# Six of 392 gather units fetched row by row by the sync engine, beside the ring

### What does this kernel compute?

```python
x = x + gnn(layernorm(x), W1, b1, W2, b2, edge_index = [src, dst])
#   gnn: agg[s] = sum over edges (s, d) of x[d];  mean = agg / max(count, 1)
#        return x @ W1.T + b1 + mean @ W2.T + b2
x = x + ffn(layernorm(x), ...)
#   ffn: scores = x @ Wg.T + bg; the best 2 of 8 experts, softmax of their scores
#        sum of weight * (relu(x @ W1[e].T + b1[e]) @ W2[e].T + b2[e])
```

### What does the change do?

Two more row buffers are added behind the ring of eight. Unit 56 of groups 0 and 1, and units 54 and 108 of groups 2 and 3, are no longer gathered by GpSimd, which passes over them. Their row numbers are turned into one row by TensorE and kept by VectorE as a list; the sync engine loads them 16 at a time into registers and issues one transfer of 1 KB for each of the 256 rows, spread over the units before (1536 transfers in all). The table of buffer offsets sends the segments of these units to the new buffers. The arena grows by 2100 words a partition, and the scratch for dynamic DMAs is set to 8192.

```diff
--- before.py
+++ after.py
@@ -44,6 +44,22 @@
 SEG0 = [sum(SEGS[:g]) for g in range(NG + 1)]
 RUN = SEGS[0:NG - 1] + [UNITS[NG - 1] + NT - 1]
 ALL = SEG0[NG - 1] + RUN[NG - 1]
+ALONE = [(56,), (56,), (54, 108), (54, 108)]
+ROWS_EACH = HALVES * P
+ALONE_UNITS = [UNIT0[g] + k for g in range(NG) for k in ALONE[g]]
+BUFFERS = 2
+
+
+def alone_before(g):
+
+    return sum(len(a) for a in ALONE[:g])
+
+
+def gathered_into(v):
+
+    return sum(1 for u in range(v % RU, v + 1, RU) if u not in ALONE_UNITS)
+
+
 CHMAX, UMAX, SMAX = max(CH), max(UNITS), max(SEGS)
 
 COUNTS = 1023
@@ -242,7 +258,7 @@
         gate_w = sb("gate_w", [P, DK, E])
         gate_b = sb("gate_b", [P, E])
 
-        ROOM = 23100
+        ROOM = 25200
         arena = sb("arena", [P, ROOM])
         room = [0]
 
@@ -256,8 +272,10 @@
         def take16(n):
             return take(-(-n // 2), F16)[:, 0:n]
 
-        rows_flat = take(RU * HALVES * W)
+        rows_flat = take((RU + BUFFERS) * HALVES * W)
         rows = rows_flat.rearrange("p (r h w) -> p r h w", h=HALVES, w=W)
+        row_list = [take(2 * ROWS_EACH, I32) for _ in range(2)]
+        row_col = take(2 * HALVES)
         free_from = room[0]
         val1 = take(EC)
         blk2 = take16(2 * EC).rearrange("p (c r) -> p c r", r=2)
@@ -294,7 +312,7 @@
         until = [take(UMAX, I32) for _ in range(2)]
         unit, low, high, picked = (take(SMAX) for _ in range(4))
         lane_of = arena[:, room[0]:room[0] + HALVES * SMAX].rearrange("p (k h) -> p k h", h=HALVES)
-        unit_i, slot_t = take(SMAX, I32), take(SMAX, I32)
+        unit_i, slot_t, apart_t = (take(SMAX, I32) for _ in range(3))
         lane1 = take(CHMAX)
         laneT = take(HALVES * P).rearrange("p (h q) -> p h q", h=HALVES)
         own_b, step_b = take(P), take(P)
@@ -390,6 +408,7 @@
             "steps_ready", "segment_blocks", "segment_units", "segment_bounds", "bounds_kept", "rows_listed",
             "lanes_listed", "lanes_turned", "lanesT_kept", "lanes_picked", "tables_ready"))
         s_row = [sem(f"rows_in{r}") for r in range(RU)]
+        s_alone = [sem(f"single_rows_in{n}") for n in range(len(ALONE_UNITS))]
         s_units, s_free, s_oh16, s_oh, s_ohd, s_agg, s_sum = (sem(n) for n in ("units_in", "units_free", "onehot16_ready", "onehot_widened", "onehot_direct", "segment_multiplied", "segment_summed"))
         s_w1s, s_w1c, s_mm1, s_add1, s_bias = (sem(n) for n in (
             "w1_summed", "w1_centred", "self_done", "self_added", "bias_added"))
@@ -494,12 +513,36 @@
                 sp.wait_ge(s_agg, done[k % 16] if k < UNITS[g] - 1 else SEG0[g] + RUN[g])
                 sp.sem_inc(s_free)
 
+            def single_rows(g, i, which):
+
+                n = alone_before(g) + i
+                for a in which:
+                    if a % 16 == 0:
+                        listed[:] = loaded(ENG.SP, row_list[g % 2], i * ROWS_EACH + a, 16, NP - 1)
+                    sp.dma_start(rows[a % P:a % P + 1, RU + n % BUFFERS, a // P, 0:D], ytab[bass.ds(listed[a % 16], 1), :]).then_inc(s_alone[n], 16)
+
+            def single_rows_beside(v):
+
+                g = max(g for g in G if UNIT0[g] <= v)
+                k = v - UNIT0[g]
+                if k == 0:
+                    sp.wait_ge(s_ones, 1)
+                    sp.wait_ge(s_tab, g + 1)
+                    sp.sem_inc(s_pass)
+                for i, k_i in enumerate(ALONE[g]):
+                    single_rows(g, i, share((ALONE[g][i - 1] if i else 0, k_i - 2), ROWS_EACH, k))
+
             done = []
+            listed = []
             for v in range(UNIT0[NG]):
-                sp.wait_ge(s_row[v % RU], 16 * HALVES * (v // RU + 1))
+                if v in ALONE_UNITS:
+                    sp.wait_ge(s_alone[ALONE_UNITS.index(v)], 16 * ROWS_EACH)
+                else:
+                    sp.wait_ge(s_row[v % RU], 16 * HALVES * gathered_into(v))
                 sp.sem_inc(s_units)
                 if v >= BACK:
                     free(v - BACK)
+                single_rows_beside(v)
 
             def stored_late(blocks):
 
@@ -618,6 +661,8 @@
                 pool.wait_ge(s_rowtab, g + 1)
                 for k in range(UNITS[g]):
                     v = UNIT0[g] + k
+                    if v in ALONE_UNITS:
+                        continue
                     if v >= RU:
                         pool.wait_ge(s_free, v - RU + 1)
                     for h in range(HALVES):
@@ -1024,7 +1069,9 @@
                 pe.wait_ge(s_lane, s + 1)
                 pe.wait_ge(s_low, s + 1)
                 for h in range(HALVES):
-                    mm = pe.transpose(misc[0:UNITS[s], h * P:(h + 1) * P], lane1.rearrange("p (u h) -> p u h", h=HALVES)[:, 0:UNITS[s], h], ident[:, :])
+                    pe.transpose(misc[0:UNITS[s], h * P:(h + 1) * P], lane1.rearrange("p (u h) -> p u h", h=HALVES)[:, 0:UNITS[s], h], ident[:, :])
+                for c in range(HALVES * len(ALONE[s])):
+                    mm = pe.matmul(placed[0:1, c * P:(c + 1) * P], row_col[:, c:c + 1], ident[:, :], start=True, stop=True, skip_group_check=True)
                 mm.then_inc(s_e6, 1)
 
             def lanes_picked(s):
@@ -1202,7 +1249,7 @@
                         pe.sem_inc(s_pass)
                     if k % 16 == 0:
                         m = min(16, SEGS[g] - k)
-                        at = loaded(ENG.PE, slot[g % 2], k, m, (RU - 1) * HALVES * W)
+                        at = loaded(ENG.PE, slot[g % 2], k, m, (RU + BUFFERS - 1) * HALVES * W)
                         upto = [n_units & COUNTS for n_units in loaded(ENG.PE, need[g % 2], k // 2, m // 2, UNIT0[NG])]
                     if n >= NPS:
                         pe.wait_ge(s_sum, free_after(n))
@@ -1448,6 +1495,10 @@
                 step(v.tensor_scalar(unit_i[0:1, 0:n], unit[0:1, 0:n], float(last), float(UNIT0[s]), ALU.min, ALU.add))
                 begun(v.tensor_scalar(need[b][0:1, 0:n // 2], unit_i[0:1, 0:n].rearrange("p (j a) -> p j a", a=2)[:, :, 1], 1, None, ALU.add))
                 step(v.tensor_scalar(slot_t[0:1, 0:n], unit_i[0:1, 0:n], RU - 1, None, ALU.bitwise_and))
+                for i, k in enumerate(ALONE[s]):
+                    apart = RU + (alone_before(s) + i) % BUFFERS - (UNIT0[s] + k) % RU
+                    step(v.tensor_scalar(apart_t[0:1, 0:n], unit_i[0:1, 0:n], float(UNIT0[s] + k), float(apart), ALU.is_equal, ALU.mult))
+                    step(v.tensor_tensor(slot_t[0:1, 0:n], slot_t[0:1, 0:n], apart_t[0:1, 0:n], ALU.add))
                 begun(v.tensor_scalar(slot[b][0:1, 0:n], slot_t[0:1, 0:n], HALVES * W, None, ALU.mult))
 
             def segment_bounds(s):
@@ -1471,6 +1522,9 @@
                 step(v.tensor_scalar(w[3], w[1], P - 1, None, ALU.bitwise_and))
                 begun(v.tensor_scalar(lane1[:, 0:m], w[3], 1.0, None, ALU.add))
                 step(v.scalar_tensor_tensor(out=w[1], in0=w[0], scalar=8.0, in1=w[2], op0=ALU.mult, op1=ALU.add))
+                for i, k in enumerate(ALONE[s]):
+                    begun(v.tensor_scalar(row_col[:, HALVES * i:HALVES * (i + 1)], w[1][:, HALVES * k:HALVES * (k + 1)], 0.0, None, ALU.max))
+                settle()
                 v.sem_inc(s_lane)
                 step(v.tensor_scalar(rowidx[s % 2][:, 0:m], w[1], 0.0, None, ALU.max))
                 v.sem_inc(s_rowtab)
@@ -1478,6 +1532,8 @@
             def lanes_kept(s):
 
                 v.wait_ge(s_e6, s + 1)
+                m = ROWS_EACH * len(ALONE[s])
+                begun(v.tensor_copy(row_list[s % 2][0:1, 0:m], placed[0:1, 0:m]))
                 v.tensor_copy(laneT[0:UNITS[s]].rearrange("p h q -> p (h q)"), misc[0:UNITS[s], 0:HALVES * P]).then_inc(s_laneT, 1)
 
             def lanes_of(s):
@@ -2001,7 +2057,7 @@
         "w2": cont(a["L0_ffn_W2"].reshape(E, D, HB, P).transpose(0, 3, 2, 1)).reshape(E, P, HB * D),
         "b2": a["L0_ffn_b2"],
     }
-    nc = bacc.Bacc("TRN2", target_bir_lowering=False, num_devices=1)
+    nc = bacc.Bacc("TRN2", target_bir_lowering=False, num_devices=1, dynamic_dma_scratch_size=8192)
     args = [nc.dram_tensor(f"in_{k}", v.shape, mybir.dt.from_np(v.dtype), kind="ExternalInput").ap() for k, v in arrays.items()]
     o = nc.dram_tensor("out_0", (N, D), F32, kind="ExternalOutput").ap()
     gnn_moe(nc, *args, o)
```

### What did one profiled run look like?

One profiled execution on the slowest core, in us unless ns is written; L12 is line 12 of the kernel. 1 busy time (PEld: TensorE's weight loads), 2 busy tenths in 40 slices (PEclk: granted clock), 3 DMA queues, 4 the chain that ended last, 5 costly groups with the idle time before them and its releaser, 6 DMA issues.

```text
span 2101.8 us, 40453 instructions
## 1 busy us (share of the span) xinstructions
PE 1824.9 (87%) x11165; PEld 1522.1 (72%) x11165; DVE 1031.8 (49%) x2288; ACT 818.4 (39%) x2421; POOL 1229.7 (59%) x1141
## 2 busy tenths in 40 slices
PE   6867988899877697977787677999999999999998
PEld 4735765577645585755565465899999999999997
DVE  6858867887557785743455468631111111111111
ACT  5912751166411264600000056754444444444443
POOL 2166777677767677766677763344544445445443
PEclk9979999999989899988988789999999999999999
DMA  9233233333333323333444365772344242432421
GB/s 310 88 86 88 79 90 88 88 86 86 90 89 91 90 85 89 89 99 109 126 121 116 91 204 193 241 214 59 99 120 118 38 119 37 120 94 61 117 39 19
DMA packets 113104, 224.24 MB, mean 107 GB/s; under 512 B 27286, under 2 KB 76604, under 8 KB 107094
## 3 DMA queue, kind: packets, MB, share of 16 engines
q0 software_dynamic: 61152, 129.45, 24.9%
q1 hardware_dynamic: 32576, 74.98, 10.4%
q10 hardware_dynamic: 19254, 18.32, 2.8%
HBM read 371.77 MB, written 34.91 MB: 193 GB/s over the span
## 4 chain that ended last, share of the span: by engine, by line
PE 73%; issue 8%; DVE 7%; another core or an unknown queue 6%; POOL 2%; DMA 2%; ACT 2%; DVEq 1%; SPq 0%; POOLq 0%; ACTq 0%
PE bank L1220 21%; PE bank L1255 18%; PE bank L1271 17%; PE bank L1001 6%; PE bank L1195 3%; POOL arena L625 2%; DVE agg L1882 1%; PE bank L1085 1%; PE bank L1243 1%; PE bank L1047 1%; DMA arena<-ytab,arena 1%; PE bank L976 1%; DMA gw<-in_gw2t 1%; PE bank L1120 1%
## 5 line engine op out<-in xcount | busy, mean ns | idle before, releaser
L625 POOL DMA_INDIRECT arena<-ytab,arena x784 | 836.8, 1067 | 341.1 <-issue 211.8
L1220 PE MATMUL bank<-arena 128*128 x2356 | 661.8, 408 | 71.3 <-issue 30.4
L1220 PEld LDWEIGHTS bank<-arena 128*128 128x128 f32 x2356 | 435.7, 206 | 170.6 <-issue 101.8
L894 ACT ACTIVATE arena<-bank,agg 128x128 f32<-128x128 f32 x840 | 308.4, 368 | 403.7 <-PE bank L1255 310.8
L1882 DVE TENSOR_TENSOR agg<-agg,bank 128x257 f32 x589 | 247.0, 419 | 347.9 <-PE bank L1220 170.6
L1255 PEld LDWEIGHTS bank<-arena,agg 128*128 128x128 f32 x3360 | 392.6, 193 | 7.8 <-issue 2.8
L1255 PE MATMUL bank<-arena,agg 128*128 128x128 f32 x3360 | 394.3, 276 | 2.4 <-issue 2.4
L1271 PE MATMUL bank<-agg,arena 128*128 128x256 f32 x1680 | 380.0, 379 | 0.0
L658 POOL DMA_INDIRECT out<-arena x105 | 170.9, 1628 | 321.4 <-issue 233.3
L1271 PEld LDWEIGHTS bank<-agg,arena 128*128 128x128 f32 x1680 | 311.0, 190 | 37.9
L765 ACT ACTIVATE arena<-arena 128x1024 f32<-128x1024 f16 x104 | 109.9, 1057 | 433.0 <-DVE arena L1585 286.2
(11 more groups left out here) (267 smaller groups left out, 1632.6 us busy)
## 6 DMA issues: line engine op xcount, KB each, us to landing
agg<-in_w SPq DMA_DIRECT2D x210, 1024.0 KB
agg<-in_b SPq DMA_DIRECT2D x105, 128.0 KB
arena<-ytab,arena POOLq DMA_INDIRECT x784
ytab<-arena SPq DMA_DIRECT2D x12, 512.0 KB, 3.2
arena<-in_xt ACTq DMA_DIRECT2D x24, 256.0 KB
node<-in_x SPq DMA_DIRECT2D x6, 896.0 KB, 12.3
agg<-in_xt SPq DMA_DIRECT2D x6, 896.0 KB, 12.8
out<-node ACTq DMA_DIRECT2D x6, 896.0 KB
```

The lines of the kernel that those rows point to most:

```text
L625: pool.indirect_dma_start(out=rows[:, v % RU, h, 0:D], out_offset=None, in_=ytab[:, :], in_offset=bass.IndirectOffsetOnAxis(ap=rowidx[g % ...
L894: act.activation(hT[:, m, :], hidden_bank(j, m)[:, 0:T], ACT.Relu, bias=b1b[:, b, m:m + 1]).then_inc(s_fr, 1)
L1220: mm = pe.matmul(bank[bank_of(n)][:, 0:W], onehot[n // QUAD % 2][:, n % QUAD, h, :], pair[:, h * W:(h + 1) * W], start=(h == 0), stop=(h = ...
```

### How long did it take before?

| | us |
|---|---|
| time, median of 3 | 2111.45 (2107.52 to 2112.91) |
| profiled execution: its own time | 2103.58 |
| profiled execution: its span | 2101.8 |
| PE busy | 1824.9 (87%) |
| POOL (GpSimd) busy | 1229.7 (59%) |
| DVE (VectorE) busy | 1031.8 (49%) |
| ACT (ScalarE) busy | 818.4 (39%) |

### Did it help?

Slower: a run takes 6.8% more time than it did.

| | before | after |
|---|---|---|
| time, median (lowest to highest), us | 2110.78 (2107.52 to 2113.87) | 2254.58 (2247.98 to 2258.35) |
| span of the profiled execution, us | 2101.8 | 2233.6 |

The ratio is 1.0677, 95% interval 1.066 to 1.0694: slower by 143.8 us (2254.58 - 2110.78).

The account below looks back on a forecast made before the run. GpSimd was taken to set the gather stage's pace mostly, matmuls in places. Of 16 us won, 8 us stay, less 1 to 2 us of vector steps: about 6 us less, 2105 us, range 2094 to 2145.

Parts of the forecast that it names:

- The relief of GpSimd: Gather stage: 12 gathers fewer on GpSimd, 16 us at most to be won, of which 8 us stay.
- where the matmuls set the pace: Gather stage, 180 places where the sync engine waits for matmuls: about half of the 16 us expected lost.
- The tables: Two or three small vector steps, matrix transposes and a copy per group; group 0's on the path: 1 to 2 us.
- The sync engine's time: Beside some 320 units: 4.8 rows of 0.5 us and 0.3 lists of 2.0 us, about 3.0 us, just a unit's time.
- the waits to be filled: Sync engine's waits, some 490 us for matmuls and 134 us for gathers; the bulk would be filled.
- The hope: Sync engine's issues: small one-row transfers somewhat cheaper than the bulk ones, at 0.33 to 0.37 us a plain issue.
- The way to a slower kernel: Sync engine at 0.6 us a row: 160 us at worst, 30 us if the ring absorbs most, 2140 us; slower: chance 0.35.

### Why was the prediction wrong?

The forecast was 2105 us, a little faster, with 2094 to 2145 as the range; the kernel went from 2110.78 to 2254.58 us.

**The main cause.** The sync engine is the only one that tells TensorE that a unit has landed and GpSimd that a buffer is free. While it issues 4.8 single rows beside each unit, its own work takes longer than a unit took before, and the gather stage goes at its pace: 3.48 us a unit for 2.99 over 320 units, 156.5 us. In the stretches of the last two groups in which rows are issued it waited 217 us of 313 and 182 us of 317 before, and 4.4 us of 358 and 4.0 us of 372 after. TensorE's waits for an announcement rose from 15.5 to 218 us and GpSimd's for a buffer from 126 to 316 us, while the sync engine's waits for landed gathers fell from 134 to 26 us. With the six units gathered by GpSimd again, all else left as changed, the kernel took 1.0004 of the time before. With the rows of the last group divided between the sync engine's queue and the scalar engine's, that group's pace fell from 3.51 to 3.19 us a unit, at the same number of transfers.

**The relief of GpSimd: too small in the forecast.** It was put at 16 us for 12 gathers, of which half was to be lost where the matmuls set the pace. With each of the six units filled by two bulk transfers, 12 issues in place of 1536, the kernel was 15.6 us faster (ratio 0.993, 0.9905 to 0.9955, so 10 to 20 us): most or all of it stays.

**The tables: 1 to 2 us expected, too little to be seen.** With the six units gathered by GpSimd and the tables, buffers and smaller scratch kept, the ratio was 1.0004 (0.9987 to 1.002), an interval wider than the term. The Trainium skill ("SBUF — State Buffer", section "SBUF size: 192, 224, or 256?") puts the scratch for descriptors at 16 KiB. Set to 8192 here, it made no difference to the gathers in that run, 1065 ns for 1067.

**The sync engine's time: the step that failed.** Its new work was summed as 4.8 rows of 0.5 us and 0.3 lists of 2.0 us, 3.0 us a unit. Measured it is 4.8 x 0.54 + 0.3 x 1.08 = 2.9 us. That the sum came out is partly luck: the lists were cheaper than thought, and of a row's 0.54 us 0.2 us are long pieces that nobody had foreseen. What failed is what followed from the sum. A demand equal to all of a unit's time was taken to fit, and the sum of 2105 us holds nothing for it. The forecast's own figures spoke against it: 320 units of 3.0 us are 960 us of new work, and the waits to be filled were 491 us for matmuls and 134 us for gathers, 625 us, or 818 us with the 192.9 us that the profile puts down to no engine. Nothing was set aside for the engine's old work either: announcing and freeing took 0.34 us a unit and its own lists 0.15 us (26 of 2.25 us over 392 units). With them the sum is 3.4 us, and 3.48 came; waiting has next to no part in it. The hope was that single rows are issued more cheaply than bulk transfers. That held for the issue alone, 0.225 us in the middle for 0.366 us of the bulk stores, but not for the row with its register work, 0.54 us.

**The way to a slower kernel had the right name and the wrong price.** It was said that at 0.6 us a row the engine would need 0.5 us a unit too much, 160 us at worst, and that the ring would take up most of that, leaving 30 us. The worst came, 156.5 us, though not by its sum: a row took 0.54 us, and the old work made up the rest. A ring of eight buffers can even out single late units. Against an engine that is late at every unit for 50 to 100 units on end it did not help, and buffers come free only through that same engine; no run changed the ring's size, so this part is argued.

**Half the rows were not half the load.** With 2.4 rows beside each unit in the last two groups, and none in the first two, the kernel took 1.0068 (1.0046 to 1.0091) of the time before. A row then took the sync engine 0.75 us, and beside the rows of the last group it waited only 13 us of 340: the queue was nearly full again, that group lost 0.16 us a unit, and TensorE waited 53 us for announcements. So no run shows plainly whether such a queue costs anything while it has time to spare.

**Not the transfers.** The same 1536 transfers from fixed row numbers, without lists and registers, cost 11 us net instead of 144, or 26 us if the relief of 15.6 us is added. The Trainium skill ("DMA: Bandwidth & Descriptors", section "Issuing engines are not separate DMA queues") says that issuing from several engines saves only issue time, usually small beside the transfer. The traces agree with the first half, since dividing the issue was all that was changed when the last group sped up. "Usually small" did not hold for rows of 1 KB: the queue spent 0.54 us on each, 827 us in all, and waited 0.9 us in all for them to land.

What stays open: why a row whose number comes from a register costs 0.75 us at half the rate and 0.54 us at the full one. The long pieces described below are the larger part of it at half the rate, and their cause is not known.

### What carries over to other kernels?

Before giving an idle-looking engine more work, add up its time for one turn of the loop, old work included, and compare it with the turn; a sum that equals the turn made a slower kernel here, and the buffers did not help, as the engine that frees them was the one that was late. A queue that hands on announcements is not free because it mostly waits: its waiting is the slack that keeps the others on time. A transfer for each row has a price at the issuing queue; where the address comes from a register, the list and the register work cost nearly as much again (0.54 us and 0.07 us of list a row, for 0.33 us with fixed row numbers).

### What did the hardware show that was not expected?

The sync engine's queue at times stands for mostly 0.6 to 0.75 us between one instruction and the next, at register operations and moves as well as at issues, and often several times in a row: four instructions in 2.8 us, from 716.44 us on. In the changed kernel 416 pieces over 0.55 us made 308 of the rows' 827 us; with half the rows in two groups alone, 322 pieces made 256 of 385 us; with fixed row numbers, 244 made 199 of 504 us. Packets of GpSimd's gathers were in flight during 59% of that time in the changed kernel, and during 39% of the other row time. That is a lead and no proof; no run took the gathers away, and the cause stays open. Packets of the two queues of kind "instruction" were in flight no more often in the long pieces than in the other row time, 2 to 4% for each in both.

A load of up to 16 numbers into the sync engine's registers has no one price. The 96 new lists took 1.14 us in the middle and 1.44 us at most. The 26 old ones took 1.86 us in the middle and up to 3.96 us in the same kernel, and 2.03 us and up to 6.2 us in the kernel before.
